# An attention block with a mixture of experts: expert tiles taken per block, workspaces zeroed once, a 17-column recurrence

## The diff under test

A chunk is now four blocks (the last ones three and one). Each block contributes the tiles that are already full, by a fixed quota, and only the last block of a chunk takes the partly filled ones, so 163 tiles are run instead of 170, 118 of them in the twelve scan steps and 45 after them. A table of tiles is made for every block instead of every chunk. The workspaces are three regions of 18,304, 18,304 and 6,016 rows, for `xs_dram` and for `y_dram`; the sync queue writes zeros to all of them before the first tile, and `fill` goes. The stages of a tile are spread over more ticks. In the recurrence a slice of 17 columns moves by one column per position, and the sum that normalises is one of the 17, so the separate sum and `step_row` go. The results of blocks 8 to 15 get buffers of their own in `h_T`.

```diff
-CHUNKS = ((0, 3), (3, 3), (6, 3), (9, 3), (12, 3), (15, 1))
+CHUNKS = ((0, 4), (4, 4), (8, 4), (12, 3), (15, 1))
 NCH = len(CHUNKS)
+REGION_OF = (0, 1, 0, 1, 2)
+NREG = 3
 LAST = {blk0 + nb - 1: n for n, (blk0, nb) in enumerate(CHUNKS)}
 CHUNK_OF = {blk: n for n, (blk0, nb) in enumerate(CHUNKS) for blk in range(blk0, blk0 + nb)}
-NT = [2 * G * nb + E - 1 for _, nb in CHUNKS]
-TILE0 = [sum(NT[:n]) for n in range(NCH + 1)]
-NTILES = TILE0[NCH]
-MAXT = max(NT)
+RTILES = [max(G * nb + 1 for n, (_, nb) in enumerate(CHUNKS) if REGION_OF[n] == r) for r in range(NREG)]
+REGION = [128 * k for k in RTILES]
+SPARE = E - 1
+NROWS = [E * rows + 128 * SPARE for rows in REGION]
+QUOTA = [(1 if blk == CHUNKS[CHUNK_OF[blk]][0] else 8) + (14 if blk in LAST else 0) for blk in range(NBLK)]
+TILE0 = [sum(QUOTA[:blk]) for blk in range(NBLK + 1)]
+NTILES = TILE0[NBLK]
+TILE_BLK = [blk for blk in range(NBLK) for _ in range(QUOTA[blk])]
+MAXQ = max(QUOTA)
...
+PER_BLOCK = {0: 9, 1: 8, 2: 11, 3: 12, 4: 8, 5: 8, 6: 11, 7: 12, 8: 8, 9: 8, 10: 11, 11: 12}
+COMBINE = {4: 0, 5: 1, 6: 2, 7: 3, 8: 4, 9: 5, 10: 6, 11: 7}
+OWN = 8
+
+TICK_OF = [s * TICKS + STEP0 + 16 * k // n for s, n in PER_BLOCK.items() for k in range(n)]
+DENSE0 = len(TICK_OF)
+TICK_OF += [FINAL * TICKS + STEP0 + k for k in range(NTILES - DENSE0)]
+TILE_AT = {u: i for i, u in enumerate(TICK_OF)}
+assert len(TILE_AT) == NTILES and DENSE0 == TILE0[13]
...
+X_AT = at_stage(1, 1)
+HIDDEN_AT = at_stage(2, 2)
+RELU_A_AT = at_stage(3, 3)
+RELU_B_AT = at_stage(4, 3)
+OUTPUT_AT = at_stage(5, 4)
+DONE_AT = at_stage(6, 5)
+STORE_AT = at_stage(7, 6)
...
+READY = {0: 0, 1: 0, **{blk: (blk - 2) * TICKS + 14 for blk in range(2, NBLK)}}
+LOAD_AT, WEIGHTS_AT = {}, {}
+for _i, _u in enumerate(TICK_OF):
+    LOAD_AT.setdefault(max(_u - 6, min(_u - 1, READY[TILE_BLK[_i]])), []).append(_i)
+    WEIGHTS_AT.setdefault(max(_u - 2, min(_u - 1, READY[TILE_BLK[_i]])), []).append(_i)
...
+ZROWS = 2048
+
+
+def zero_count(r):
+
+    return 16 * ((NROWS[r] + ZROWS - 1) // ZROWS)
...
+        def results(blk, k, g):
+
+            if blk < OWN:
+                return yc[:, blk % 2, k, g, :]
+            return h_T[:, 2 * (blk - OWN) + k, D * g:D * (g + 1)]
...
+            def zero(dram, r, semaphore):
+                for row in range(0, NROWS[r], ZROWS):
+                    k = min(ZROWS, NROWS[r] - row) // 128
+                    sp.dma_start(dram[r][row:row + 128 * k, :].rearrange("(k p) d -> p k d", p=128),
+                                 zeros[:, :].unsqueeze(1).to_broadcast([128, k, D])).then_inc(semaphore[r], 16)
+
+            sp.wait_ge(s_const, 1)
+            for r in (0, 1, 2):
+                zero(xs_dram, r, s_xzero)
+                zero(y_dram, r, s_yzero)
...
+                if i == TILE0[blk]:
+                    sp.wait_ge(s_tabs, blk + 1)
                     for b in range(2):
-                        sp.wait_ge(s_sc[b], 128 * ((blocks - b + 1) // 2))
-                    sp.wait_ge(s_fill, 16 * NCH + 128 * (n + 1))
+                        sp.wait_ge(s_sc[b], 128 * ((blk + 2 - b) // 2))
+                    sp.wait_ge(s_xzero[REGION_OF[CHUNK_OF[blk]]], zero_count(REGION_OF[CHUNK_OF[blk]]))
...
-            for n_th in range(NCH):
-                row = ROW0[n_th] + E * REGION[n_th]
-                pool.dma_start(xs_dram[row:row + 128, :], zeros[:, :]).then_inc(s_fill, 16)
-
...
-            def fill(n_th):
-
-                for e in range(E):
-                    pool.indirect_dma_start(xs_dram, bass.IndirectOffsetOnAxis(fill_at[:, e:e + 1], 0), zeros[:, :],
-                                            None).then_inc(s_fill, 16)
-
             def gather(blk):
 
 
-                b, n_th = blk % 2, CHUNK_OF[blk]
-                pool.wait_ge(s_yslot, n_th + 1)
+                b = blk % 2 if blk < OWN else 2 + blk - OWN
+                blk0, nb = CHUNKS[CHUNK_OF[blk]]
                 for q in range(RING):
-                    pool.wait_ge(s_give[q], 16 * ring_uses(TILE0[n_th + 1], q, RING))
-                if blk >= 2:
+                    pool.wait_ge(s_give[q], 16 * ring_uses(TILE0[blk0 + nb], q, RING))
+                if 2 <= blk < OWN:
                     pool.wait_ge(s_out[b], 16 * G * (blk // 2))
...
+                        at = slots[:, k, G * blk + g:G * blk + g + 1]
+                        pool.indirect_dma_start(results(blk, k, g), None, y_dram[REGION_OF[CHUNK_OF[blk]]],
                                                 bass.IndirectOffsetOnAxis(at, 0)).then_inc(s_yc[b][g], 16)
...
-                    fill(LAST[blk - 1])
-                for nxt in COMBINE.get(s + 1, ())[0:2]:
-                    gather(nxt)
             rstd_of(2 * NBLK - 1)
             scatter(NBLK - 2, (0,))
             rstd_of(2 * NBLK)
             scatter(NBLK - 2, (1,))
-            fill(NCH - 2)
+            for blk in (8, 9):
+                gather(blk)
             scatter(NBLK - 1)
-            fill(NCH - 1)
-            for blk in COMBINE[FINAL + 1] + REST:
+            for blk in range(10, NBLK):
                 gather(blk)
...
             def step_exp(s, j):
-                if j == 0:
-                    act.wait_ge(s_cross, s + 1)
-                else:
-                    act.wait_ge(s_col, s * N_COL + 2 * j)
-                act.activation(wgt[:, j, 0:j + 1], cross[:, 0:j + 1, j], ACT.Exp, scale=-1.0,
-                               bias=neg_max[:, j:j + 1]).then_inc(s_e, 1)
+                act.wait_ge(s_col, s * N_COL + 2 * j)
+                act.activation(wgt[:, j, 0:j + 1], cross[:, 0:j + 1, j - 1], ACT.Exp, scale=-1.0,
+                               bias=neg_max[:, j - 1:j]).then_inc(s_e, 1)
...
             def step_mix(s, j, place):
 
 
-                dve.wait_ge(s_e, s * TB + j + 1)
-                if j:
-                    dve.wait_ge(s_row, s * TB + j)
-                dve.scalar_tensor_tensor(prod[:, TB, 0:j + 1], wgt[:, j, 0:j + 1], 1.0, cross[:, 0:j + 1, TB],
-                                         ALU.mult, ALU.mult, accum_out=col[:, TB:TB + 1]).then_inc(s_zsum, 1)
-                dve.tensor_tensor(prod[:, 0:TB, 0:j + 1], cross[:, 0:j + 1, 0:TB].rearrange("p l i -> p i l"),
-                                  wgt[:, j, 0:j + 1].unsqueeze(1).to_broadcast([128, TB, j + 1]),
+                now = slice(j, j + TB + 1)
+                z = Z - j
+                if j == 0:
+                    dve.wait_ge(s_cross, s + 1)
+                    dve.reciprocal(z_inv, cross[:, 0, Z:Z + 1]).then_inc(s_zinv, 1)
+                    place(1)
+                    dve.wait_ge(s_zinv, s * TB + 1)
+                    dve.tensor_scalar(cross[:, 0, now], cross[:, 0, now], z_inv, None, ALU.mult).then_inc(s_col, 1)
+                    place(2)
+                    dve.wait_ge(s_col, s * N_COL + 1)
+                    dve.tensor_tensor(neg_max[:, 0:TB - 1], cross[:, 0, 0:TB - 1], neg_max[:, 0:TB - 1], ALU.min
+                                      ).then_inc(s_col, 1)
+                    place(3)
+                    return
+                dve.wait_ge(s_e, s * (TB - 1) + j)
+                dve.tensor_tensor(prod[:, :, 0:j + 1], cross[:, 0:j + 1, now].rearrange("p l i -> p i l"),
+                                  wgt[:, j, 0:j + 1].unsqueeze(1).to_broadcast([128, TB + 1, j + 1]),
                                   ALU.mult).then_inc(s_prod, 1)
-                dve.wait_ge(s_zsum, s * TB + j + 1)
-                dve.reciprocal(z_inv, col[:, TB:TB + 1]).then_inc(s_sum, 1)
                 place(4 * j + 1)
-                dve.wait_ge(s_prod, s * TB + j + 1)
-                dve.tensor_reduce(col[:, 0:TB], prod[:, 0:TB, 0:j + 1], AX.X, ALU.add).then_inc(s_sum, 1)
+                dve.wait_ge(s_prod, s * (TB - 1) + j)
+                dve.tensor_reduce(col[:, :], prod[:, :, 0:j + 1], AX.X, ALU.add).then_inc(s_sum, 1)
                 place(4 * j + 2)
-                dve.wait_ge(s_sum, 2 * (s * TB + j + 1))
-                dve.tensor_scalar(cross[:, j, 0:TB + 1], col[:, :], z_inv, None, ALU.mult).then_inc(s_col, 1)
+                dve.wait_ge(s_sum, s * (TB - 1) + j)
+                dve.reciprocal(z_inv, col[:, z:z + 1]).then_inc(s_zinv, 1)
+                dve.wait_ge(s_zinv, s * TB + j + 1)
+                dve.tensor_scalar(cross[:, j, now], col[:, :], z_inv, None, ALU.mult).then_inc(s_col, 1)
                 if j + 1 < TB:
-                    dve.scalar_tensor_tensor(neg_max[:, j + 1:TB], col[:, j + 1:TB], z_inv, neg_max[:, j + 1:TB],
+                    dve.scalar_tensor_tensor(neg_max[:, j:TB - 1], col[:, 0:z], z_inv, neg_max[:, j:TB - 1],
                                              ALU.mult, ALU.min).then_inc(s_col, 1)
                 place(4 * j + 3)
 
-            def step_row(s, j):
-
-                dve.wait_ge(s_col, s * N_COL + 2 * j + 1)
-                dve.scalar_tensor_tensor(cross[:, 0:j + 1, j], wgt[:, j, 0:j + 1], z_inv,
-                                         unit[:, TB - 1 - j:TB], ALU.mult, ALU.mult).then_inc(s_row, 1)
-
```

(181 more changed lines are left out.)

219 lines of the change are left out of this document (94 added, 125 removed), and 6 rows, old and new, of the table TILE_TICKS.

## The computation

```python
mod = (silu(c) @ wmod).reshape(32, 6, 1, -1)              # sa, ca, ga, sb, cb, gb
h = layernorm(x) * (1 + ca) + sa
q = h @ wq_w + wq_b
def step(buf, q_i):                                       # buf: the last 64 rows, B x 64 x D
    ki = concat([buf, zeros(B, 1, D)], axis=1)
    alpha = softmax(einsum('bwd,d->bw', q_i[:, None, :] * ki, w2_w) + w2_b)
    v_i = einsum('bwd,bw->bd', ki, alpha)
    return concat([buf[:, 1:], v_i[:, None]], axis=1), v_i   # 192 steps, one after the other
x = x + ga * layer_norm(tanh(v) * h + h)
h = layernorm(x) * (1 + cb) + sb
gates = softmax(top2(h @ router_w + router_b))            # 2 of 8 experts per token
out = x + gb * sum_e gate_e * (relu(h @ W1[e] + b1[e]) @ W2[e] + b2[e])
```

## Baseline

| what | value |
|---|---|
| median of three runs | 1029.13 us |
| the profiled execution: its own time, its span | 1026.25 us, 1024.3 us |
| PE busy, share of the span | 692.6 us, 68% |
| VectorE busy | 653.4 us, 64% |
| ScalarE busy | 445.0 us, 43% |
| GpSimd busy | 411.9 us, 40% |
| mean granted TensorE clock | 0.80 of full speed |
| moved by DMA | 107.39 MB, 105 GB/s over the span |
| chain that ended last, by engine | PE 46%, DVE 24%, POOL 7%, sync queue 7%, issue 6%, ACT 6% |
| DMA busy, first eight slices of 25.6 us, in tenths | 9 9 4 0 0 0 0 1 |

### Profiler output for the unedited kernel

How to read it: one execution, slowest core, us unless ns; L and a number is a source line. 1 busy time by engine, 2 the same in 40 slices (tenths; PEclk the granted TensorE clock), 3 DMA queues, 4 the chain that set the end, 5 groups by cost and what they waited for, 6 DMA issues and landing times.

```text
span 1024.3 us, 26663 instructions
## 1 busy us (share of the span) xinstructions
PE 692.6 (68%) x8094; PEld 614.0 (60%) x8094; DVE 653.4 (64%) x3280; ACT 445.0 (43%) x1541; POOL 411.9 (40%) x575
## 2 busy tenths in 40 slices
PE   2227223269697887878796959788797964998860
PEld 2116122158577676767685858667686953898750
DVE  6492555985858686787968586887677675031033
ACT  0332211326363555545372726355564732565440
POOL 6491144722030514533332533351463236742064
PEclk9556655669888888889696979788898996899995
DMA  9940000134141434434343614243463532766552
GB/s 173 141 122 17 0 21 21 38 80 131 38 134 48 127 94 115 115 100 118 80 119 85 169 42 142 67 132 107 111 175 78 137 94 68 218 191 192 152 148 57
DMA packets 116381, 107.39 MB, mean 105 GB/s; under 512 B 15985, under 2 KB 88625, under 8 KB 116242
## 3 DMA queue, kind: packets, MB, share of 16 engines
q1 hardware_dynamic: 104242, 84.30, 33.0%
q0 software_dynamic: 9920, 20.34, 6.7%
q10 hardware_dynamic: 2080, 1.05, 0.3%
HBM read 75.22 MB, written 27.26 MB: 100 GB/s over the span
## 4 chain that ended last, share of the span: by engine, by line
PE 46%; DVE 24%; POOL 7%; SPq 7%; issue 6%; ACT 6%; DMA 3%; ACTq 0%; POOLq 0%; DVEq 0%
PE ps_h L975 14%; PE ps_y L993 10%; PE ps_wide L928 6%; SPq L399 3%; PE ps_y L994 2%; PE ps_wide L950 2%; PE ps_wide L943 2%; POOL yc L630 2%; DVE prod L1439 2%; PE ps_x L968 2%; PE ps_scan L908 2%; POOL x_sb L581 2%; DVE col L1446 2%; ACT hid L757 2%; PE ps_wide L872 1%
## 5 line engine op out<-in xcount | busy, mean ns | idle before, releaser
L975 PE MATMUL ps_h<-x_T,w_cur 128*128 128x128 f32 x1360 | 206.1, 299 | 10.1 <-issue 5.9
L975 PEld LDWEIGHTS ps_h<-x_T,w_cur 128*128 128x128 f32 x1360 | 180.8, 206 | 37.9 <-issue 27.2
L757 ACT ACTIVATE hid<-ps_h,b_sb 128x128 f32<-128x128 f32 x680 | 195.3, 378 | 7.6 <-issue 7.1
L993 PE MATMUL ps_y<-w_sb,hid 128*128 x1360 | 184.2, 279 | 19.0 <-ACT y_out L765 18.3
L993 PEld LDWEIGHTS ps_y<-w_sb,hid 128*128 128x128 f32 x1360 | 166.7, 193 | 24.3 <-issue 24.1
L630 POOL DMA_INDIRECT yc<-y_dram,y_slots x128 | 123.5, 965 | 135.1 <-DMA out_dram<-yc 56.4
L593 POOL TENSOR_TENSOR rstd<-mv,eps_t 128x4 f32<-128x4 f32 x32 | 6.4, 200 | 380.6 <-DVE mv L1164 301.6
L609 POOL DMA_INDIRECT xs_dram<-h_rows,slots x128 | 129.2, 1009 | 46.0 <-issue 43.3
L744 ACT ACTIVATE wgt<-cross 128x1 f32<-128x1 f32 (+3 forms) x192 | 61.9, 322 | 117.7 <-DVE cross L1451 60.3
L1437 DVE SCALAR_TENSOR_TENSOR prod<-wgt,cross 128x1 f32<-128x1 f32 (+3 forms) x192 | 33.1, 172 | 122.0 <-ACT wgt L744 119.5
L968 PE MATMUL ps_x<-ident,xg 128*128 128x128 f32 x170 | 52.0, 306 | 66.6 <-ACT x_T L750 53.1
(11 more groups left out here) (220 smaller groups left out, 1354.7 us busy)
## 6 DMA issues: line engine op xcount, KB each, us to landing
w_cur<-in_L_ffn_W_dram SPq DMA_DIRECT2D x170, 256.0 KB
xg<-xs_dram SPq DMA_DIRECT2D x170, 64.0 KB
y_dram<-y_out SPq DMA_DIRECT2D x170, 64.0 KB
x_sb<-in_L_attn_feature_dram SPq DMA_DIRECT2D x32, 128.0 KB, 10.7
out_dram<-yc SPq DMA_DIRECT2D x64, 64.0 KB
ring_rows<-v_rows SPq DMA_DIRECT2D x48, 64.0 KB
w_sb<-in_L_ffn_W_dram SPq DMA_DIRECT2D x8, 256.0 KB, 4.5
xs_dram<-h_rows,slots POOLq DMA_INDIRECT x128
```

The source lines that it names most:

```text
L757: m = act.activation(hid[:, i % 2, f, :], ps_h[:, i % 2, 128 * f:128 * (f + 1)], ACT.Relu, bias=b1_sb[:, e, f:f + 1])
L975: m = pe.matmul(ps_h[:, i % 2, 128 * f:128 * (f + 1)], w1_cur[:, i % WRING, 128 * f:128 * (f + 1)], x_T[:, i % 2, :], start=True, stop=True)
L993: pe.matmul(ps_y[:, 0:128], hid[:, i % 2, f, :], w2_sb[:, e, f, :], start=(f == 0), stop=False)
```

## On the chip

The edit cost 2.4% of the run time.

The changed kernel took 1054.53 us, median of four runs (1051.92 to 1056.95), against 1028.77 us for the kernel before (four runs, one more than in the table above): a ratio of 1.0245, 95% interval 1.0221 to 1.0269. The profiled execution took 1051.92 us with a span of 1049.3 us, 25.0 us more than the span before.

A forecast was written before the change was run, and what follows sets the result against it. The prediction took three stretches to matter: idle DMA time before the scan, the twelve scan steps, and the tail. Its terms, +80 - 45 - 63 = -28 us, gave 1001 us, range 950 to 1075.

The forecast's parts named there:

- 80 us lost at the start: Before the scan and in step 0: zeroing ahead of the tile loads and nine new tiles delay first values, 221 to 300 us.
- 63 in the tail: After the last values: about 30 us won by filling the gap, about 25 by gathers, some 8 by one tile and fills.
- The runaway case: Zeroing before the scan at 118 GB/s takes 370 us, kernel ends at about 1200 us; chance of slower overall 0.30.
- 45 us from the scan steps: Scan steps: pitch 51.5 us instead of 55.6, by spread tiles, ten a step, no separate sum, against a table every block.
- The fill of the gap after the last values: Tail: eight of 45 tiles need nothing from the last two blocks and fill PE's 40 us gap; about 30 us won.
- The gathers: Tail: with buffers of their own, two of three blocks' gathers move under the tiles; about 25 us won.
- the 8 us from one tile and the fills: Tail: one tile fewer and the fills gone win some 8 us.

## Review

### Why the prediction was wrong

The prediction was 1001 us: 80 us lost at the start, 45 won in the scan steps and 63 in the tail, 28 won in all. In the profiles the kernel lost 57 at the start, won 1 in the steps and 31 in the tail: 25 lost.

**Main cause of the loss.** All 43.6 MB of zeros stand in the sync engine's program ahead of the first tile's load. The engine issued them until 226.9 us, PE got the first tile at 233.2 us, and no compute engine worked from 200 to 220 us. With the same zeros, but only the first region's 18.7 MB ahead of the first tile, PE began at 185.0 us and the kernel took 1011.2 us, 1.7% faster than the kernel before: this one placement costs about 43 us, more than the whole measured loss. The Trainium skill, page "DMA: Bandwidth & Descriptors", section "Issuing engines are not separate DMA queues", says that the time it takes the sequencer to initiate a DMA is usually small relative to the DMA. The trace has that for the first transfer alone (0.69 us); from then on an issue took some 3.6 us, the pace of the transfers themselves (1.05 MB in 3.6 us is 290 GB/s). That the engine is held because its queue is full is our reading; no run changed the size or the number of the transfers.

**This step held, with too large a size.** The prediction put the zeros ahead of step 0's loads, had them done at 255 us at the rate of the fast loads (257 GB/s), and 80 us lost by the first values. They were issued by 226.9 us and landed by about 232, at 279 to 298 GB/s, and 57 us were lost. The time split: 4.9 us until step 0 begins (GpSimd's longer list of constants put the first scaling at 44.5 us instead of 32.6) and 52.5 us in step 0. The runaway case, zeroing at the rate of the slow strided load (118 GB/s), did not come.

**The step that failed: 45 us from the scan steps.** The prediction took 51.5 us a step (the pitch, from one step's values to the next) instead of 55.6, from tiles spread over the sixteen positions, from ten tiles a step instead of 10.3, and from the separate sum that goes. The pitch stayed at 55.5 us, though the eleven steps run 9.9 tiles each where the kernel before ran 11.0. The sum was worth nothing: with the new recurrence alone the kernel before took 1035.0 us, 0.5% more, and while most of that is a longer list of constants at the start (4.9 us), the positions of step 0, which had no tiles in either, took 30.5 us instead of 29.8. The sum had overlapped the product and cost 0.11 us a position; the reciprocal that had run beside the product now stands in the chain and costs 0.20. The spread did shorten the positions, from 40.1 to 36.4 us, but the outputs of the last two tiles moved to the next step's boundary (from the transpose of `prob_T` to that of `cross`), which grew from 4.1 to 7.8 us. The prediction counted what the spread takes off the positions and not where the tiles' last stages then land. It also reckoned with an even ten tiles a step: the kernel runs eight, eight, eleven and twelve in turn. The steps of eight came at 51.3 us, as forecast, but those of eleven and twelve, where most positions still carry a tile, at 59.0. In a run of the changed kernel with its tiles one per tick from the first position on, the boundary went back to 3.9 us, the positions to 41.8 and the kernel to 1073.8 us, so the spread itself is worth having; nearly all its gain is in the steps of eight tiles, at every other position (positions of 31.7 us against 42.0).

**The tail was mis-sized: 63 us forecast, 31 measured.** The fill of the gap after the last values held: the first of the last tiles came 11.6 us after them instead of 37.4 us (900.2 against 869.6 us, less 888.7 and 832.3), 26 us won where 30 were expected. The gathers were to give 25 us, by buffers of their own that let two blocks' worth move under the tiles. They gave 5.5: from the last tile's output to the end it was 34.4 us and is 28.9. The trace says why; GpSimd's gathers of blocks 12 to 15, first of the kernel before, then of the changed one (start us, us, and in brackets the idle time before and what ended it):

```profile
970.15 0.94 POOL L630 DMA_INDIRECT yc<-y_dram,y_slots  x1 [39.88 <-DMA y_dram<-y_out]
...
995.54 0.94 POOL L630 DMA_INDIRECT yc<-y_dram,y_slots  x1 [5.66 <-DMA out_dram<-yc]
```

```profile
999.82 0.95 POOL L674 DMA_INDIRECT h_T<-y_dram,slots  x1 [33.74 <-DMA y_dram<-y_out]
```

In both kernels 32 gathers, 1.25 us each, begin when the tiles of blocks 12 to 14 are stored, some 20 us before the last tile's output. The prediction took the tiles to end at 975 us, but the last tile's output ended at 989.9, so half of these gathers already ran under the tiles, and half still stand behind them. What the blocks' own buffers took away is one wait for a buffer, of 5.66 us. This is read from the traces; no run changed it. Nor did the 8 us from one tile and the fills come: the 45 tiles took 120.1 us from 900.2 us, the 46 before 120.2, as the first six ran among block 15's epilogue, until 920 us, at a granted clock of 0.64 to 0.67.

Open: why the positions with one tile per tick took 41.8 us and not the 40.1 of the kernel before, with fewer tiles. A table for every block is one candidate; it was not tried alone. The granted clock is another: over these positions it was 0.85 there and 0.90 before. The new recurrence does not explain it by itself: alone in the kernel before it left the positions at 40.1 us.

### What to carry to other kernels

Work that is "only DMA" in an idle stretch is free until something urgent has to be issued behind it by the same engine: put bulk transfers in the order of need and let them out in pieces between the urgent ones. Before an operation is removed from a dependent chain, look at what overlaps it in the timeline; an operation in another's shadow is worth little (here 0.11 us), and one moved behind a reduction has its full price (here 0.20 us). When a pipeline is spread out, ask where its last stages land, and what stands behind them in program order.

### What the hardware showed

Issuing ran at the transfers' own pace: 42 transfers of about 1 MB, in 512-byte rows, each held the sync engine some 3.6 us, 0.69 us only for the first. A transfer landed 10.0 us after its issue (the median), so about three were under way at a time.

TensorE's clock is lower at the start of a step's positions than over all of them. In the ten microseconds from the transpose of `cross` on it was 0.50 to 0.61 of full speed in steps 1 to 11 of the run with one tile per tick, and 0.50 to 0.66 in the kernel before; over all sixteen positions it was 0.78 to 0.90 and 0.88 to 0.92. In one step of the former the granted clock was 0.51 (the lower level, 1.2 GHz) in the first ten microseconds with tiles, after a boundary in which PE worked 4.2 of 10 us, and 1.00 (2.4 GHz) after that:

```profile
688.00:698.00 10.00, 4.22 (x151) 3.08 (x152) 9.10 (x49) 2.94 (x10) 3.70 (x6) 0.61 0.34 76
694.00:704.00 10.00, 7.68 (x67) 5.70 (x67) 6.50 (x40) 4.78 (x18) 6.47 (x7) 0.51 0.61 187
704.00:722.00 18.00, 17.00 (x195) 14.59 (x192) 8.64 (x48) 12.41 (x44) 8.75 (x12) 1.00 0.34 97
```

A tile's first product (eight matmuls) took 2.0 us there and 0.89 us later, so the first two tiles of this step cost about 1.1 us more each in that product alone.
